# A decoder layer on one core: transposed query and key projections for pairs of segments, scores in rows of 32, and the shared expert's down products waiting part by part

## The chip, the cores and the metric

The kernel runs on one core of a Trainium2 chip. The metric is the device time of one execution in microseconds (us), lower being better. The kernel before takes 1518.81 us, the median of three runs (1513.79 to 1522.55). One further execution was profiled; it took 1529.66 us, and its recorded span is 1527.6 us.

## The reference, cut to what matters

The input `x` is 4 batches of 1024 tokens with 256 features. One layer does three things, each followed by a residual sum and a layer norm: self-attention within segments of 128 tokens, cross-attention to 77 context tokens, and a mixture of eight experts with one shared expert.

```
# self-attention, 16 heads of 64, segments of 128 tokens, 16 memory slots per head
x = seq * rsqrt(mean(seq*seq) + eps) * g
q, k, v = split(x @ w_qkv.T)
q, k = rope(q), rope(k)            # pairs of features turned by the token's angle
k, v = concat(memory, k), concat(memory, v)
scores = q @ k.T * 64**-0.5, causal mask, softmax over 144 keys
out = (attn @ v) @ w_out.T
x = layernorm(x + out)
# cross-attention, 16 heads of 16, then x = layernorm(x + ...)
# experts: top 2 of 8, plus for every token
so = (silu(x @ sw_gate) * (x @ sw_up)) @ sw_down      # inner width 352
x = layernorm(x + routed + sigmoid(x @ shared_gate_w.T) * so)
```

All is computed in float32 accuracy. The large products are done in float16 with each operand split into a high and a low part, three matmuls for one (`PASSES`).

## The kernel before

The program is one launch with two parts. `self_attention` works through 32 segments (two of them are called a pair below, an even one and the odd one after it) and, mixed between their steps, the cross-attention of the tile of 512 tokens (4 segments) that is complete. `experts` follows with the last tile's cross-attention, the routed experts for two groups of tokens and the shared expert.

The order of the work is written out by hand. Every engine walks through the same list of steps and does its own part of each, so an instruction that waits holds up everything behind it on that engine. The list for a segment `s` is a string, `ORDER`; `BEFORE` is the list ahead of the first segment. A small letter with a number is a step of segment `s` or of the next, a capital letter is a step of segment `s - 1`:

- `x`: transpose 128 tokens of `x` (TensorE), copy out the high part (ScalarE) and the low part (VectorE).
- `p`: project 512 output columns. Tokens are the rows of the result. `p0` to `p3` are queries and keys: VectorE multiplies by cosine and sine (L1230 to L1233) and GpSimd adds the two (L1044). `p4` and `p5` are values, copied out by ScalarE. `g` scales the angles by the segment's rms factor (L1199).
- `r`: four transposes of the turned queries or keys of eight heads (L1116), copied out by ScalarE (L1349, L1353), so that a head's 64 features lie on partitions.
- `s`: for four heads, two matmuls that write the causal mask (L1128) and four that add the scores (L1132), with the features of one head on partitions 0 to 63 and of another on 64 to 127. VectorE takes the minimum (L1238), ScalarE four exponentials (L1361).
- `n`: reciprocal (VectorE, L1246) and normalising (GpSimd, L1053). `t`: four transposes of probabilities (L1139), copied out by ScalarE (L1371). `m`: one transpose of the memory's probabilities (L1143, L1367).
- `a`: probabilities times values for all 16 heads (L1153, L1162); it waits for all copies of `t` and `m`. ScalarE (L1376) and VectorE (L1251) split the result. `y`: half of the output projection (L1171, L1260).

PSUM is a ring of eight banks that the steps take in the order of the list; a step waits until its bank was read out.

In the experts' part, `shared_steps` lists the shared expert for a tile `j`: `up` for three parts of the inner width (L1573: six gate and six up matmuls each), `hi` that splits a hidden part (ScalarE L1745, VectorE L1660), and `down` twice (L1583, 18 matmuls each). `down` waits for the last `hi` of the tile. In the second group this list is interleaved with gathers of the routed results (GpSimd L1542), their sums (VectorE L1701) and the final norms.

Of the kernel before, what the change touches and what calls it, by code (L numbers as in the profile page):

```python
# [7 lines left out]
F16 = mybir.dt.float16  # L8
# [5 lines left out]
P = 128  # L14
# [33 lines left out]
RMS_SCALE = QKV_X * QKV_W  # L48
# [7 lines left out]
BEFORE = "w0 x0 x1 g w1 p0 w2 p1 w3 p2 r0 w4 p3 r1 w5 p4 r2 p5 r3 wo x0 x1".split()  # L56
ORDER = "g0 T2 s0 p0 n0 p1 T3 M1 s1 p2 r0 n1 A0 s2 t0 r1 p3 Y0 n2 t1 m0 s3 r2 p4 Y1 x0 n3 p5 x1 r3".split()


def segment_steps(s):  # L60


    if s < 0:
        first = True
        for step in BEFORE:
            kind, k = step[0], step[1:]
            if kind == "w":
                yield ("w", len(CHUNKS) if k == "o" else int(k))
            elif kind == "g":
                yield ("gain", 0)  # L70
            elif kind == "x":
                yield ("x", 0 if first else 1, int(k))
                first = first and k == "0"
            else:
                yield (kind, 0, int(k))
        return
    for step in ORDER:
        kind, k = step[0], int(step[1:])
        n = {"x": s + 2, "p": s + 1, "r": s + 1, "g": s + 1}.get(kind, s - 1 if kind.isupper() else s)
        if 0 <= n < SEGS:  # L80
            yield ("gain", n) if kind == "g" else (kind.lower(), n, k)
# [171 lines left out]
USES = {kind: 1 for kind in "x p r t m y ck cv cb tx cq cs ca cw to co t2 cr kp".split()}  # L253
USES["a"] = USES["cs"] = USES["s"] = 2
# [628 lines left out]
def self_attention(nc, c):  # L883
# [6 lines left out]
    with ExitStack() as ctx:  # L890
# [38 lines left out]
        pmT = sb("mem_probs_transposed", [P, 2, SEG])  # L929
        sums = sb("probs_sum", [P, H])  # L930
# [6 lines left out]
        rope_in = [sem("rope_in0"), sem("rope_in1")]  # L937
# [14 lines left out]
        s_rope = sem("rope_scaled_ready")  # L952
# [12 lines left out]
        SMALL = 16 * 8  # L965
# [4 lines left out]
        def _(sp):  # L970

            rw.credit(sp)
            sp.sem_inc(s_roped, 1)

            def load(T):

                if T >= 3:
# [875 lines left out]
```

## Time and profile before

| what | value |
|---|---|
| median of three runs | 1518.81 us |
| profiled execution | 1529.66 us, span 1527.6 us |
| TensorE matmul busy | 1393.8 us, 91% |
| VectorE, ScalarE, GpSimd busy | 827.7, 830.9, 667.5 us |
| first score matmul (start of segment 0) | 41.7 us |
| last `a` step of self-attention | 1045 us |
| mean granted TensorE clock | 0.959 |

A group row gives line, engine, operation, names, shapes and count, then busy time in us, the mean ns of one instruction, and the engine's idle time before them with what ended it. Matmuls overlap in the pipeline, so the mean duration of one is longer than the time that it takes from the stream; the distance from one start to the next start in a timeline is the better price.

### The profile page before, as it was taken

Reading aid. Unit: us, or ns where it says so; the run is one execution under the profiler, and the core shown is the slowest. Engines: PE = TensorE matmul, PEld = TensorE weight load, DVE = VectorE, ACT = ScalarE, POOL = GpSimd, SP = SyncE. Lnnn points to the kernel's source line nnn. Section 1 sums busy time; section 2 is a strip of 40 time slices with the busy share of each in tenths; the row PEclk is TensorE's granted clock in tenths of the full one; section 3 lists DMA queues with packets and bytes.
Section 4 is the critical chain, followed back from the end, with each engine's and each line's share of the span. In section 5 each row is a group of like instructions: output and inputs, shape, how many; then the busy total and the mean of one; then the engine's idle time right before and its main releaser. Section 6 shows DMA issues by size and latency. Waiting matters only on the chain. (4 is left out here: it accounts for less than half of the span.)

```text
span 1527.6 us, 30199 instructions
## 1 busy us (share of the span) xinstructions
PE 1393.8 (91%) x10360; PEld 992.4 (65%) x10360; DVE 827.7 (54%) x2103; ACT 830.9 (54%) x2365; POOL 667.5 (44%) x744
## 2 busy tenths in 40 slices
PE   3899999999999999989989999998988899999965
PEld 1566677677767667755766776685566677776633
DVE  4555564665655566475635657543543544555354
ACT  4566665765566666645646656654534344445422
POOL 2455564554464455445435545432641350431172
PEclk9999999999999999979998999999999999999987
DMA  7081101101300210110011002004752452453241
GB/s 209 1 274 46 42 22 54 35 22 42 101 21 21 69 42 22 54 37 22 21 54 35 21 32 74 12 1 135 247 173 67 151 182 83 138 159 111 90 128 55
DMA packets 100639, 118.59 MB, mean 78 GB/s; under 512 B 17942, under 2 KB 88899, under 8 KB 100496
## 3 DMA queue, kind: packets, MB, share of 16 engines
q1 hardware_dynamic: 80480, 75.80, 15.7%
q10 hardware_dynamic: 13872, 24.09, 4.8%
q0 software_dynamic: 6144, 16.79, 3.5%
q8 instruction: 91, 1.49, 0.4%
q14 instruction: 52, 0.43, 0.1%
HBM read 64.61 MB, written 52.04 MB: 76 GB/s over the span
## 5 line engine op out<-in xcount | busy, mean ns | idle before, releaser
L1110 PE MATMUL ps_work<-w_qkv_split,x_transposed_split 128*128 128x512 f16 x1152 | 287.7, 391 | 14.9 <-DVE x_transposed_split L1218 8.9
L1361 ACT ACTIVATE probs<-ps_work,score_bias 128x144 f32<-128x144 f32 x512 | 187.8, 380 | 148.9 <-DVE score_bias L1238 148.9
L1044 POOL TENSOR_TENSOR roped<-rot_cos,rot_sin 128x512 f32<-128x512 f32 x128 | 165.7, 1295 | 143.5 <-DVE rot_sin L1233 143.4
L1053 POOL TENSOR_TENSOR probs<-probs,sum_reciprocal 128x512 f32<-128x512 f32 x128 | 137.7, 1076 | 139.0 <-DVE sum_reciprocal L1246 138.9
L1110 PEld LDWEIGHTS ps_work<-w_qkv_split,x_transposed_split 128*128 128x128 f16 x1152 | 110.3, 100 | 134.8 <-issue 34.9
L1230 DVE TENSOR_TENSOR rot_cos<-ps_work,rope_scaled 128x512 f32<-128x512 f32 x128 | 87.7, 685 | 84.9 <-PE ps_work L1110 72.0
L1238 DVE TENSOR_REDUCE score_bias<-ps_work 128x2 f32<-128x288 f32 x256 | 104.4, 449 | 52.9 <-PE ps_work L1132 52.1
L1542 POOL DMA_INDIRECT x_scores<-values_by_expert,pair_place x64 | 63.7, 996 | 144.9 <-DMA values_by_expert<-pairs_out 98.1
L1646 DVE SCALAR_TENSOR_TENSOR silu_gate<-ps_m,silu_gate 128x352 f32<-128x352 f32 (+2 forms) x102 | 57.3, 562 | 117.2 <-PE ps_m L1610 71.7
L541 POOL TENSOR_TENSOR x_scores<-x_scores,x_max 128x1232 f32<-128x1232 f32 x32 | 72.0, 2249 | 99.5 <-DVE x_max L726 99.4
L1361 ACT ACTIVATION_READ_ACCUMULATOR probs<-ps_work,score_bias 128x1 f32 x512 | 104.7, 204 | 0.0
L1371 ACT COPY probs_transposed<-ps_work 128x512 f32<-128x512 f32 x128 | 76.1, 595 | 45.0 <-PE ps_work L1139 42.3
L1629 PE MATMUL ps_m<-w_down_split,x_then_y 128*128 (+1 forms) x702 | 90.5, 274 | 9.8 <-DVE pairs_transposed_split L1679 9.1
L1132 PE MATMUL ps_work<-k_transposed,q_transposed 64*128 64x144 f32 x1024 | 98.8, 312 | 0.0
L1171 PE MATMUL ps_work<-w_out_split,ads_out_transposed_split 128*128 128x256 f16 x768 | 97.3, 278 | 0.0
L1171 PEld LDWEIGHTS ps_work<-w_out_split,ads_out_transposed_split 128*128 128x128 f16 x768 | 76.5, 100 | 24.6 <-issue 4.5
L1610 PE MATMUL ps_m<-w_gate_split,pairs_transposed_split 128*128 x468 | 85.6, 320 | 6.5 <-ACT pairs_out L1771 5.9
L1732 ACT ACTIVATE silu_gate<-ps_m 128x352 f32<-128x352 f32 (+2 forms) x102 | 50.3, 494 | 75.6 <-PE ps_m L1610 39.9
L1132 PEld LDWEIGHTS ps_work<-k_transposed,q_transposed 64*128 64x128 f32 x1024 | 71.0, 188 | 31.0 <-issue 31.0
L1529 POOL DMA_INDIRECT tokens_by_expert<-x_to_scatter,pair_place x64 | 63.5, 992 | 57.9 <-DVE tile_expert L822 31.1
L1067 POOL TENSOR_TENSOR expert_weights_split<-expert_weights,expert_weights_split 128x768 f16<-128x768 f32 x27 | 44.4, 1644 | 99.8 <-ACT expert_weights L1335 99.8
L1610 PE MATMUL ps_m<-w_up_split,pairs_transposed_split 128*128 x468 | 85.0, 319 | 1.4 <-DVE x_then_y L1688 1.4
(224 smaller groups left out, 2989.9 us busy)
## 6 DMA issues: line engine op xcount, KB each, us to landing
expert_split<-expert_weights_split ACTq DMA_DIRECT2D x27, 384.0 KB, 2.6
tokens_by_expert<-zero_rows SPq DMA_DIRECT2D x2, 4992.0 KB, 26.0
x_then_y<-tokens_by_expert SPq DMA_DIRECT2D x78, 128.0 KB
values_by_expert<-pairs_out SPq DMA_DIRECT2D x78, 128.0 KB
x_then_y<-in_x SPq DMA_DIRECT2D x8, 512.0 KB, 4.0
x_rows<-x_heads_then_x SPq DMA_DIRECT2D x8, 512.0 KB, 4.9
x_split_rows<-x_transposed_split SPq DMA_DIRECT2D x8, 512.0 KB, 2.8
acc<-x_rows SPq DMA_DIRECT2D x8, 512.0 KB, 5.3
```

Source lines behind the costliest of these rows:

```text
L541: pool.tensor_tensor(x, x, bcast(c.mx[:, t % 2, :].rearrange("p (g h) -> p g h", g=KD), 3, NCTX), ALU.subtract).then_inc(c.s_sub, 1)
L1044: pool.tensor_tensor(roped[:, k, :, :].rearrange("p h (s j) -> p s h j", s=2), rot_a[:, k % 2, :].rearrange("p (s h j) -> p s h j", s=2, h=8),
L1053: pool.tensor_tensor(prob[:, heads, 0:SEG], prob[:, heads, 0:SEG], bcast(rc[:, heads], 2, SEG), ALU.mult).then_inc(s_norm, 1)
L1110: ins = pe.matmul(at, xT[:, s % 2, zx, h, :], wqkv[:, zw, h, ch * 512:(ch + 1) * 512], start=(h == 0 and z == 0), stop=(h == KD - 1 and z ...
L1132: ins = pe.matmul(out[z][:, p * NK:(p + 1) * NK], qT[half, cur, 2 * k + p, :], kt[half, cur, 2 * k + p, :], start=False, stop=(p == 1))
L1171: ins = pe.matmul(at[:, 0:D], oT[:, zo, 4 * k + j, :], wo[:, zw, 4 * (j // 2) + 2 * k + j % 2, :], start=(j == 0 and z == 0), stop=(j == 3 ...
L1230: dve.tensor_tensor(rot_a[:, k % 2, :].rearrange("p (q j) -> p q j", q=16), at.rearrange("p (q j) -> p q j", q=16), bcast(cos, 1, 16), ALU ...
L1238: dve.tensor_reduce(nm[:, 4 * k:4 * k + 4].rearrange("p (h z) -> p z h", z=2)[:, z, :], c.slot(use + z)[:, 0:2 * NK].rearrange("p (h k) -> ...
L1361: ins = act.activation(prob[:, head, :], c.slot(use + z)[:, p * NK:(p + 1) * NK], ACT.Exp, bias=nm[:, head:head + 1], scale=-1.0, accum_ou ...
L1371: act.copy(pT[:, 4 * k:4 * k + 4, :], at.rearrange("p (h t) -> p h t", h=4)).then_inc(drained, 1)
L1610: ins = pe.matmul(ps_m[:, u % 4, 0:I], xq[:, q % 2, zx, k, :], w_e, start=(k == 0 and p == 0), stop=(k == KD - 1 and p == 2))
L1629: ins = pe.matmul(at[:, 0:D], hQ[0:m, q % 2, zh, n * P:(n + 1) * P], w_t, start=(n == 0 and p == 0), stop=(n == len(IT) - 1 and p == 2))
```

## The change

Queries and keys are now projected transposed, for a pair of segments at once. A step `q` (8 for a pair) has the weights as the stationary operand and 256 tokens as the moving one: 12 matmuls with 256 columns instead of 6 with 512. Its result has features on partitions: of four heads, 32 features each in the first half of the bank and the other 32 in the second half. VectorE turns them with angles that are laid out by token (`cos_sin_by_token`), and GpSimd's sum is written straight into `q_rotated` and `k_rotated`. The steps `r` and `g` are gone. The angles are loaded once, by 8 DMAs that repeat 32 rows four times, transposed by 16 matmuls and copied by ScalarE (`c`). Since the rms factor no longer sits in the angles, `x` is scaled ahead of its transpose by ScalarE (`u`).

A score step has eight heads: four mask matmuls, then 16 score matmuls on 32 partitions each, two per head, into four banks. Its minima and exponentials come in two halves, `s` and `e`. There are two lists of steps now, `EVEN` and `ODD`; all eight `q` of the next pair stand in the odd segment. In the shared expert, `up` of the next tile now stands twice ahead of `down`, and `down` waits for each hidden part by itself.

```diff
-BEFORE = "w0 x0 x1 g w1 p0 w2 p1 w3 p2 r0 w4 p3 r1 w5 p4 r2 p5 r3 wo x0 x1".split()
-ORDER = "g0 T2 s0 p0 n0 p1 T3 M1 s1 p2 r0 n1 A0 s2 t0 r1 p3 Y0 n2 t1 m0 s3 r2 p4 Y1 x0 n3 p5 x1 r3".split()
+BEFORE = "c0 c1 c2 c3 u0 u1 w0 x0 x1 x2 x3 w1 q0 q1 q2 w2 q3 w3 q4 w4 q5 q6 w5 q7 v0 v1 wo".split()
+EVEN = "s0 T2 e0 T3 M1 A0 n0 v0 n1 Y0 s1 v1 e1 Y1 u0 t0 n2 u1 t1 n3 m0 x0 x1 x2 x3".split()
+ODD = "s0 T2 e0 q0 T3 q1 M1 A0 n0 q2 n1 Y0 q3 s1 q4 e1 Y1 q5 v0 n2 t0 q6 n3 t1 q7 m0 v1".split()
...
-    pieces = [[("up", tiles[0], 0)]]
+    pieces = [[("up", tiles[0], 0)], [("up", tiles[0], 1)]]
     for j in tiles:
-        pieces += [[("up", j, 1), ("hi", j, 0)], [("up", j, 2), ("hi", j, 1)],
-                   [("hi", j, 2)] + ([("split_rows", j + 2)] if j + 2 in tiles and j > 0 else [])]
-        pieces += ([[("up", j + 1, 0)]] if j != tiles[-1] else []) + [[("down", j, 0)], [("down", j, 1)]]
+        pieces += [[("up", j, 2), ("hi", j, 0)],
+                   [("hi", j, 1), ("hi", j, 2)] + ([("split_rows", j + 2)] if j + 2 in tiles and j > 0 else [])]
+        pieces += ([[("up", j + 1, 0)], [("up", j + 1, 1)]] if j != tiles[-1] else []) + [[("down", j, 0)], [("down", j, 1)]]
...
+            for u in range(2):
+                for r in range(4):
+                    sp.dma_start(rope[:, :, u, r, :], dram["rope"][0:TB * TT, u, :].rearrange("(n p) j -> p n j", p=P)).then_inc(s_angles, 16)
...
+                    for u in range(2):
+                        cols = slice(first + u * 256, first + u * 256 + P)
                         for h in range(KD):
+                            for z, (zw, zx) in enumerate(PASSES):
+                                ins = pe.matmul(at[:, u * 256:(u + 1) * 256], wqkv[:, zw, h, cols], xT[:, r % 2, zx, h, :],
...
+                    pe.wait_ge(s_roped, s // 2 * 8 + 4 * k + 4)
+                    out = [c.slot(use + e) for e in range(4)]
+                    for e in range(4):
+                        pe.matmul(out[e][:, 0:2 * NK], identb[:, :], cmask[:, :, :], start=True, stop=False)
+                    for j in range(2):
+                        for u in range(2):
+                            for e in range(4):
+                                own = slice(32 * e, 32 * e + 32)
+                                ins = pe.matmul(out[e][:, j * NK:(j + 1) * NK], qT[own, cur, u, 2 * k + j, :],
+                                                kt[own, cur, u, 2 * k + j, :], start=False, stop=(j == 1 and u == 1))
...
-                    pe.wait_ge(s_hlo, LO["hi", j, len(IT) - 1] + 1)
                     pe.wait_ge(*rm.free(use))
-                    for t in (2 * u, 2 * u + 1):
-                        for n, (m0, m) in enumerate(IT):
+                    for n, (m0, m) in enumerate(IT):
+                        pe.wait_ge(s_hlo, LO["hi", j, n] + 1)
+                        for t in (2 * u, 2 * u + 1):
```

On TensorE, in the kernel before, the stretch that ends with the `a` step in the second segment (L1110 is a projection, L1116 the transposes of queries and keys):

```order
L1128 MATMUL ps_work<-causal_mask,identity_bf 128x288 x2
L1132 MATMUL ps_work<-k_transposed,q_transposed 128x144 x4
L1110 MATMUL ps_work<-w_qkv_split,x_transposed_split 128x512 x12
L1139 MATMUL ps_work<-identity,probs 128x128 x4
L1143 MATMUL ps_work<-identity,mem_probs 128x128
L1128 MATMUL ps_work<-causal_mask,identity_bf 128x288 x2
L1132 MATMUL ps_work<-k_transposed,q_transposed 128x144 x4
L1110 MATMUL ps_work<-w_qkv_split,x_transposed_split 128x512 x6
L1116 MATMUL ps_work<-identity,roped 128x128 x4
L1153 MATMUL ps_work<-mem_probs_transposed,mem_v_blocks 128x128 x8
L1162 MATMUL ps_work<-probs_transposed,values 64x128 x16
```

The stretch that does the same work in an even segment of the changed kernel (L1147 masks, L1152 scores, L1159 transposes of probabilities, L1173 and L1182 the `a` step, L1136 the values, L1191 the output projection):

```order
L1147 MATMUL ps_work<-causal_mask,identity_bf 128x288 x4
L1152 MATMUL ps_work<-k_rotated,q_rotated 128x144 x16
L1159 MATMUL ps_work<-identity,probs 128x128 x8
L1163 MATMUL ps_work<-identity,mem_probs 128x128
L1173 MATMUL ps_work<-mem_probs_transposed,mem_v_blocks 128x128 x8
L1182 MATMUL ps_work<-probs_transposed,values 64x128 x16
L1136 MATMUL ps_work<-w_qkv_split,x_transposed_split 128x512 x6
L1191 MATMUL ps_work<-w_out_split,heads_out_transposed_split 128x256 x12
```

Between the scores and the `a` step there were 18 projection matmuls, four transposes and a second score step; in an even segment there are only nine transposes now.

On ScalarE, the first rows of the changed kernel after the weights' DMAs (L1360 copies the angles, L1368 scales `x`, L1328 makes the high part of the weights; before, L1311 was the first after the squares):

```order
L1340 ACTIVATE x_squared,mean_square<-x_then_y 128x256 x4
L1360 ACTIVATE cos_sin_by_token<-ps_work 128x2x256 x4
L1368 ACTIVATE x_normed<-x_then_y,rms_reciprocal 128x256 x2
L1328 ACTIVATE w_qkv_split<-x_probs_transposed,rms_gain_scaled 128x512 x2
L1356 ACTIVATE x_transposed_split<-ps_work 128x128 x4
```

The copies of the angles, and with them the DMAs of the angles, now stand ahead of the first weights.

## Rows read from the trace of the kernel before

**Rows 1.** The page, busy time of each engine.
```profile
PE 1393.8 (91%) x10360; PEld 992.4 (65%) x10360; DVE 827.7 (54%) x2103; ACT 830.9 (54%) x2365; POOL 667.5 (44%) x744
```

**Rows 2.** Stretches: engines' busy us (count), granted clock, DMA share, GB/s.
```profile
68.00:90.00 22.00, 21.47 (x184) 14.93 (x182) 11.63 (x31) 13.99 (x51) 9.73 (x12) 1.00 0.23 76
200.00:400.00 200.00, 192.20 (x1514) 140.07 (x1513) 112.17 (x287) 126.81 (x377) 99.52 (x108) 0.98 0.15 49
```

**Rows 3.** Groups by line: TensorE's mask, score and query/key transposes.
```profile
L1132 PE MATMUL ps_work<-k_transposed,q_transposed 64*128 64x144 f32 x1024 | 98.8, 312 | 0.0
L1116 PE MATMUL ps_work<-identity,roped 128*128 128x128 f32 x512 | 80.1, 280 | 0.0
L1128 PE MATMUL ps_work<-causal_mask,identity_bf 128*128 128x288 bf16 x256 | 53.3, 290 | 19.5 <-ACT k_transposed L1349 9.6 <-issue 5.1 <-ACT probs L1361 3.9
```

**Rows 4.** Timeline of TensorE: start us, us, then as above.
```profile
402.97 1.47 PE L1171 MATMUL ps_work<-w_out_split,ads_out_transposed_split 128*128 128x256 f16 x12
404.28 1.47 PE L566 MATMUL ps_work<-ctx_transposed,xw_k 128*128 128x77 f32 x8
...
415.20 0.60 PE L1139 MATMUL ps_work<-identity,probs 128*128 128x128 f32 x4
415.64 0.27 PE L1143 MATMUL ps_work<-identity,mem_probs 128*128 128x128 f32 x1
415.75 0.41 PE L1128 MATMUL ps_work<-causal_mask,identity_bf 128*128 128x288 bf16 x2
416.09 0.76 PE L1132 MATMUL ps_work<-k_transposed,q_transposed 64*128 64x144 f32 x8
416.78 1.47 PE L1110 MATMUL ps_work<-w_qkv_split,x_transposed_split 128*128 128x512 f16 x6
418.09 0.60 PE L1116 MATMUL ps_work<-identity,roped 128*128 128x128 f32 x4
```

**Rows 5.** Timelines of TensorE, VectorE and ScalarE, from scores to exponentials and copies.
```profile
93.96 0.76 PE L1132 MATMUL ps_work<-k_transposed,q_transposed 64*128 64x144 f32 x8
94.96 0.81 DVE L1238 TENSOR_REDUCE score_bias<-ps_work 128x2 f32<-128x288 f32 x2
95.45 0.38 ACT L1361 ACTIVATE probs<-ps_work,score_bias 128x144 f32<-128x144 f32 x1 [1.12 <-DVE score_bias L1238]
95.82 0.37 ACT L1361 ACTIVATE probs<-ps_work,score_bias 128x144 f32<-128x144 f32 x1
...
74.52 0.60 ACT L1371 COPY probs_transposed<-ps_work 128x512 f32<-128x512 f32 x1
74.99 0.62 ACT L1349 COPY k_transposed<-ps_work 128x512 f32<-128x512 f32 x1
76.94 0.27 ACT L1367 COPY mem_probs_transposed<-ps_work 128x128 f32<-128x128 f32 x1
```

**Rows 6.** Timelines of the start: angles' DMA issue, first weights, mask.
```profile
2.66 0.51 SPq L983 DMA_DIRECT2D rope_tile<-in_rope  x1
13.40 1.32 ACT L1311 ACTIVATE w_qkv_split<-x_probs_transposed,rms_gain_scaled 128x512 f16<-128x512 f32 x2
41.17 0.23 DVE L1214 TENSOR_SCALAR causal_mask<-causal_mask 128x288 bf16<-128x288 bf16 x1
```

**Rows 7.** DMA issues: count, KB each, us to landing.
```profile
k_transposed<-in_mem_k SPq DMA_DIRECT2D x4, 32.0 KB, 3.1
```

**Rows 8.** Groups by line: VectorE's turning of queries and keys.
```profile
L1230 DVE TENSOR_TENSOR rot_cos<-ps_work,rope_scaled 128x512 f32<-128x512 f32 x128 | 87.7, 685 | 84.9 <-PE ps_work L1110 72.0 <-issue 12.8
L1232 DVE TENSOR_TENSOR rot_sin<-ps_work,rope_scaled 128x256 f32<-128x256 f32 x128 | 53.0, 414 | 0.0
```

**Rows 9.** The tail: waits, a timeline row, and a stretch with its clock.
```profile
PE ps_m L1583 <- DVE hidden_shared L1660: 12.3, 4, 3.7
1457.50 5.63 PE L1583 MATMUL ps_m<-shared_down_split,hidden_shared 128*128 128x256 f16 x36 [3.67 <-DVE hidden_shared L1660]
1450.00:1460.00 10.00, 6.33 (x30) 3.44 (x29) 7.17 (x14) 2.31 (x4) 7.56 (x9) 0.86 0.48 147
```

More of the change, by code:

```diff
@@ L47 @@
 QKV_X, QKV_W, OUT_X, OUT_W = 16.0, 64.0, 16.0, 64.0
[L48 to L57 removed]
+BEFORE = "c0 c1 c2 c3 u0 u1 w0 x0 x1 x2 x3 w1 q0 q1 q2 w2 q3 w3 q4 w4 q5 q6 w5 q7 v0 v1 wo".split()
+EVEN = "s0 T2 e0 T3 M1 A0 n0 v0 n1 Y0 s1 v1 e1 Y1 u0 t0 n2 u1 t1 n3 m0 x0 x1 x2 x3".split()
+ODD = "s0 T2 e0 q0 T3 q1 M1 A0 n0 q2 n1 Y0 q3 s1 q4 e1 Y1 q5 v0 n2 t0 q6 n3 t1 q7 m0 v1".split()
 def segment_steps(s):
[L63 to L81, printed above, removed]
+    for step in BEFORE if s < 0 else (EVEN, ODD)[s % 2]:
+        kind, k = step[0], step[1:]
+        if kind == "w":
+            yield ("w", len(CHUNKS) if k == "o" else int(k))
+            continue
+        k, pair = int(k), s // 2 + 1
+        if kind == "c":
+            yield ("c", 0, k)
+        elif kind in "ux":
+            n, k = (2 * pair + k, 0) if kind == "u" else (2 * pair + k // KD, k % KD)
+            if n < SEGS:
+                yield (kind, n, k)
+        elif kind == "q":
+            if 2 * pair < SEGS:
+                yield ("q", pair, k)
+        else:
+            n = s + 1 if kind == "v" else s - 1 if kind.isupper() else s
+            if 0 <= n < SEGS:
+                yield (kind.lower(), n, k)
 CONTEXT = "ck . cv . cb0 . cb1 . cb2 . cb3 .".split()
@@ L133, in attention_steps @@
     work = [("load", 0), ("ss", 0, 0), ("ss", 0, 1), ("ss", 0, 2), ("ss", 0, 3)]
-    for step in segment_steps(-1):
-        work += [("sr", 0), step] if step[0] == "gain" else [step]
+    work += [("sr", 0)] + list(segment_steps(-1))
     own = []
@@ new lines, in _ @@
+                    own = slice(2 * r % (TB * NB) * SEG, 2 * r % (TB * NB) * SEG + 2 * SEG)
+                    cos, sin = angles[:, 0, own], angles[:, 1, own]
+                    t, a, b = (at_.rearrange("p (u t) -> p u t", u=2) for at_ in (at, rot_a[:, i % 2, :], rot_b[:, i % 2, :]))
+                    scale = (-SCALE, 1.0)[k % 2]
+                    dve.scalar_tensor_tensor(out=a, in0=t, scalar=scale, in1=bcast(cos, 1, 2), op0=ALU.mult, op1=ALU.mult)
+                    dve.scalar_tensor_tensor(out=b[:, 0], in0=t[:, 1], scalar=-scale, in1=sin, op0=ALU.mult, op1=ALU.mult)
@@ new lines, in _ @@
+                if kind in "se":
+                    s, k = step[1:]
+                    use = USE["s", s, k]
+                    for e in (0, 1) if kind == "s" else (2, 3):
+                        act.wait_ge(s_bias, (s * 2 + k) * 4 + e + 1)
+                        for j in range(2):
+                            own = 8 * k + 4 * (e // 2) + 2 * j + e % 2
+                            ins = act.activation(prob[:, own, :], c.slot(use + e)[:, j * NK:(j + 1) * NK], ACT.Exp,
+                                                 bias=nm[:, own:own + 1], scale=-1.0, accum_out=sums[:, own:own + 1])
+                        ins.then_inc(rw.drained[(use + e) % c.slots], 1)
```

206 lines of the change are left out of this document (98 added, 108 removed).

## The prediction, made before the changed kernel was run

> **What bounds the kernel now.** I read the page's busy times first: TensorE is busy 91% of the span, no other engine over 54% [rows 1]. A share over the whole span says little, so I went to stretches next. In self-attention alone (68 to 90 us, about one segment) TensorE is busy 21.5 of 22 us, ScalarE 14.0 and VectorE 11.6; with cross-attention mixed in, TensorE is busy 192 of 200 us [rows 2]. So from the first segment to the last TensorE's stream is the bound, and the price of an edit there is start to start in its timeline [rows 4]. Who ends TensorE's few waits is in the group row of the mask: 19.5 us over 128 steps, of which 5.1 are the start [rows 3]. The start (41.7 us) and the tail are chains through several engines and were read apart [rows 6, 9].
>
> **TensorE, work removed.** (1) The transposes L1116 go: 512, in 128 fours [rows 3]. Four transposes take 0.44 us (L1139 to L1143, 415.20 to 415.64 [rows 4]). Four of the groups lie in the start; 124 x 0.44 = 54.6 us less. (2) A segment's 24 query/key matmuls with 512 columns become 48 with 256. Six of the first take 1.31 us (416.78 to 418.09), twelve of the second kind also 1.31 (L1171, 402.97 to 404.28) [rows 4]: nothing. But segments 0 and 1 get theirs in the start, where before only segment 0 did: one segment's 4 x 1.31 = 5.2 us leave the stream; the start pays for them below. (3) Scores. A step with four heads takes 0.34 for two masks and 0.69 for its scores (415.75, 416.09, 416.78 [rows 4]). In the trace each f32 matmul is two records (1024 for 512 [rows 3]), and two row groups of 64 run at once, so 8 records are 4 rounds. A round is 144 columns passed twice, 0.12 us at 2.4 GHz, granted clock near 1.00 [rows 2]; 4 x 0.12 = 0.48, and 0.21 is a fixed cost of the step. The new step, for eight heads, has 32 records. If four row groups of 32 run at once, as two of 64 do, that is 8 rounds: 0.98 + 0.21 = 1.18. Its masks: 0.34 + 2 x 0.12 = 0.58. Together 1.76 against 2 x 1.03 = 2.06: 0.30 less, 64 times, 19.2 us. No row shows groups of 32, so the ends are 8 rounds and, if only two run at once, 16 rounds (+0.98 a step, +62.5 us). I take 8: the nearest row has its groups fully in parallel. Sum of (1) to (3): -79.0 us.
>
> The Trainium skill ("TensorE: Matmul & The Clock Gate", section "Measured speedup vs the span model") gives 3.07x, not 4x, for four row groups with 32 rows and 512 columns. No row here shows it. By it the scores of a step would be longer by a third, and the whole sum smaller by some 19 us; that is a rival below.
>
> **TensorE, waits added.** In the old order, 18 projection matmuls, four transposes and another score step stood between scores and the `a` step. In an even segment only nine transposes stand there now. What must happen meanwhile on ScalarE is eight exponentials, two copies of `t` and one of `m`, one after the other, because `T2` is copied between `s` and `e` and `T3` and `M1` after `e`. From the start of the step: masks 0.58, then scores; before, the reduction came 1.00 after the scores' start, that is 0.52 after the rounds [rows 5]; now 0.58 + 0.98 + 0.52 = 2.08. The first exponential follows 0.49 later, at 2.57; eight at 0.37, two copies at 0.47 and one at 0.27 (all [rows 5]) take 4.2; `a` can begin at 6.8. TensorE has 1.76 + 2 x 0.44 + 0.11 = 2.75 us of work in that time. A stall of 4.0 us. Behind the waiting `a` stand `v0`, `Y0` and the next scores, so nothing moves ahead of it. Two even segments (2 and 4) have no cross-attention between: 2 x 4.0. In the other 13 the order puts 6 to 20 matmuls of cross-attention into the gap, 14 in the mean, at 0.11 us or a little more each (0.44 for four), about 1.9 us in all; some of that work's copies go to ScalarE in the same stretch, for which I put 0.5 back: 13 x 2.6. Sum +42 us; bounds 0 (cross-attention covers all) and 15 x 4.5 = 68. Odd segments have two `q` (2.6 us) more in that gap: 1.4 in three without cross-attention, 0.3 in 13: +8 (0 to 20). The waits that these replace are the 19.5 - 5.1 = 14.4 us before the mask [rows 3]; I take them off.
>
> **The clock.** In the tail a wait of 3.67 us is followed by a stretch with granted clock 0.86 over 10 us [rows 9], that is, some 3 us at 1.2 instead of 2.4 GHz: 1.4 us lost. I expect this behind 11 of the 15 even stalls: +15 us (0 to 30).
>
> **Start.** The angles come by 8 DMAs, each 0.51 us of SP's issue [rows 6], 8192 pieces of 128 bytes. The nearest row is the four loads of `mem_k`, 32 KB each in pieces of 64 bytes, 512 pieces in one: 3.1 us to landing [rows 7]. If such loads pass at one per 0.7 us, 8192 pieces need 11 us, beside the loads of the weights, which go on at the same time. Landed at 10 us at the earliest, 20 at the latest; I take 17, where before ScalarE began the weights at 13.4 [rows 6]. Then four copies at 0.5 to 0.6 and two scalings at 0.4 stand ahead: +3.1. So weights begin 6.7 us later (3 to 10). VectorE, whose negated mask ends the start at 41.2 [rows 6], gets four more turnings of 0.69 + 2 x 0.41 = 1.51 [rows 8], less some overlap, 5.6 with two small ones, but was idle for part of the start, which can take some of them. +9.4 us in all (3 to 16). The 20 small loads instead of 8 are on SP and needed only at the first score: nothing.
>
> **Other engines.** ScalarE loses 128 copies of 0.6 and gains 32 scalings of 0.4; VectorE loses `g`; GpSimd's sum is as large. Neither is late in an odd segment. None of this pays while TensorE is the bound, and in the even stalls it is not what ScalarE is doing: nothing.
>
> **Tail.** `down` waited 12.3 us in four places [rows 9]. One more `up` (2 x 1.3 us) stands ahead of three of them, and the part-by-part wait lets the first matmuls go. Up to about 1480 us, though, GpSimd's gathers are the chain, so the first two count little. I take -6 (0 to -12).
>
> **Sum.** -79.0 + 42 + 8 - 14.4 + 15 + 9.4 - 6 = -25 us. Against the profiled execution: 1529.7 - 25 = 1504.7 us. The median of the runs lies 10.9 us below the profiled execution, and I take the same difference off it: 1518.8 - 25 = 1494 us.
>
> **Rivals.**
> (A) Four row groups overlap only in part. 8 rounds become 10.4: 2.4 x 0.12 x 64 = +19 us, result 1513. For it: the four have to be loaded from one stream. Against: the two of 64 show no loss.
> (B) Slower: only two row groups of 32 run at once. One mechanism in L1152: 16 rounds, +62.5, result 1556. It decides from about 11 rounds on (each costs 64 x 0.12 = 7.8 us, and the gain is 25). Nothing in the rows excludes it.
> (C) The even stalls do not appear, since the cross-attention and ScalarE's lighter load cover them. -79 + 9.4 - 6 = -76, result 1443. Against: the dependence runs through ScalarE's own order.
> (D) Slower too: the stalls are near their upper ends with the clock down longer (68 + 20 + 30 instead of 42 + 8 + 15): +53, result 1547.
> (E) The down part does nothing: +6, inside the main case's own range.
>
> **Numbers.** Forecast -25 with its own range 1475 to 1512: chance 0.44. (A) 0.13, (B) 0.11, (C) 0.14, (D) 0.13, others 0.05. The range that holds 8 in 10 reaches from most of (C) to most of (D): 1452 to 1545. A measurement of this kernel tells about 0.5%, 7.6 us, from no change. Faster: main case nearly whole, (C), and a part of (A): 0.62. Same: 0.10. Slower: 0.28.
>
> **What would show it.** The transposes of queries and keys absent, and 1.76 us from the first mask to what follows the scores: (1) and (3) right; 2.0 or more there is (A), 2.7 is (B). Before L1173, in even segments, a wait of 2 to 4 us on ScalarE's copies; none is (C). Granted clock below 1.00 after them. The first score at 48 to 54 us instead of 41.7. Waits before `down` of under 4 us in all. I am wrong if odd segments show waits of several us, or if VectorE turns out to hold the stream there.

## The result and the profile after

The changed kernel takes 1626.1 us, the median of four runs (1622.4 to 1628.8), beside 1520.7 us for the kernel before on the same chip. The ratio is 1.0697, with a 95% interval of 1.0671 to 1.0723: slower by 7.0%. The forecast was 1494 us with a range from 1452 to 1545 us.

The busy times on the page of the changed kernel:

```profile
PE 1376.3 (85%) x11656; PEld 1054.8 (65%) x11656; DVE 800.5 (49%) x2071; ACT 776.5 (48%) x2273; POOL 663.7 (41%) x744
```

Two stretches of its trace (start and end, length, busy us of TensorE, its weight loads, VectorE, ScalarE and GpSimd with counts, granted clock, DMA share, GB/s). The first stretch runs from the first `a` step to the last, the second to the end of the span:

```profile
81.20:1143.40 1062.20, 919.94 (x8466) 727.64 (x8466) 531.96 (x1443) 543.79 (x1734) 483.19 (x536) 0.92 0.11 35
1143.40:1620.60 477.20, 414.39 (x2898) 297.85 (x2898) 234.46 (x563) 200.55 (x439) 159.77 (x179) 0.96 0.43 135
```

The same two stretches of the kernel before:

```profile
68.30:1045.20 976.90, 933.34 (x7253) 668.33 (x7252) 556.21 (x1470) 597.69 (x1830) 484.62 (x533) 0.97 0.14 47
1045.20:1527.60 482.40, 420.49 (x2898) 302.71 (x2898) 236.29 (x563) 200.76 (x439) 160.56 (x179) 0.94 0.42 134
```

Compared with [rows 1], TensorE's busy time is 17.5 us less and the span 93.0 us more. The rows divide the 93.0 us without remainder: the first `a` begins 12.9 us later (81.2 for 68.3), the stretch up to the last `a` is 85.3 us longer, and the rest is 5.2 us shorter. The middle one is the case. Three terms come out of its row:

- Idle time of TensorE is length less busy: 976.9 - 933.3 = 43.6 us before, 142.3 us after, 98.7 more.
- Time at the lower of the two clock levels, from the clock's records: 59.0 us before, 167.9 after. (The row gives it roughly: 2 x (1 - 0.92) x 1062 = 170.) Work done at half clock takes twice as long. Where TensorE was idle the lower clock costs nothing more, so only the part in which a matmul ran counts: 52.5 us before, 143.5 after. Half of it is lost: 26.3 and 71.8 us, 45.5 more.
- What is left, busy time less that loss, is the work at full clock: 907.1 before, 848.2 after, 58.9 less.

So the work that the change was to take away was taken away; 98.7 us of waiting and 45.5 us of clock were put on top. The following table carries the three terms for every kernel that was run, in us. Each is for the stretch between its own first and last `a` step, in the profiled execution; that of balanced took 1635.5 us, 10.6 above its median. All kernels from changed to far_apart but before_down have the same steps and should have the same work (filled_waits with its extra matmuls on top). The column has 840 to 852 for them, so a difference of some 10 us in it tells little.

| kernel | median, its ratio to before | idle | half clock, of it busy | work at full clock |
|---|---|---|---|---|
| before | 1520.7 | 43.6 | 59.0, 52.5 | 907.1 |
| changed | 1626.1, 1.0697 | 142.3 | 167.9, 143.5 | 848.2 |
| balanced | 1624.9, 1.0678 | 148.5 | 135.2, 123.7 | 852.2 |
| filled_waits | 1633.5, 1.0731 | 122.1 | 139.9, 123.8 | 892.1 |
| before_down | 1519.9, 1.0000 | 42.5 | 46.3, 42.8 | 907.3 |
| angles_later | 1621.0, 1.0655 | 138.0 | 185.5, 161.4 | 847.2 |
| copies_first | 1560.6, 1.0278 | 107.7 | 95.8, 86.7 | 849.3 |
| relisted | 1542.0, 1.0152 | 93.9 | 88.9, 78.2 | 845.4 |
| far_apart | 1496.2, 0.9858 | 62.5 | 95.6, 76.5 | 839.9 |
| before_apart | 1482.4, 0.9765 | 29.3 | 20.5, 19.3 | 897.2 |

Who ends the waits of the changed kernel is in its view of waits (engine, name and line waited at, releaser; us in total, times, longest):

```profile
PE ps_work L1173 <- ACT mem_probs_transposed L1387: 39.7, 28, 4.6
PE ps_work L1112 <- DMA probs_transposed<-in_rope: 21.5, 1, 21.5
PE ps_work L630 <- ACT x_probs_transposed L865: 16.2, 11, 2.4
PE ps_work L1107 <- ACT x_normed L1368: 15.9, 11, 2.8
PE ps_work L657 <- ACT x_heads_then_x L355: 11.9, 11, 2.6
PE ps_work L674 <- issue: 11.5, 5, 3.6
PE ps_work L610 <- ACT probs L1381: 9.2, 10, 3.5
```

The same view of the kernel before. There the masks waited (L1128), and not the `a` step; the lines of cross-attention have numbers lower by one, and the last row, of the shared expert, is used further below:

```profile
PE ps_work L1128 <- ACT k_transposed L1349: 9.6, 14, 1.8
PE ps_work L673 <- issue: 6.8, 5, 4.0
PE ps_work L656 <- ACT x_heads_then_x L354: 3.6, 4, 2.2
PE ps_work L629 <- ACT x_probs_transposed L864: 2.6, 4, 1.0
...
PE ps_m L1573 <- ACT silu_gate L1732: 5.2, 1, 5.2
```

The `a` step (L1173) holds 39.7 us. That is less than a third of the 142.3 us. L630 and L657 are steps of cross-attention, whose code the change does not touch, and they wait 28.1 us instead of 6.2; L610, also cross-attention, waits 9.2 us for a bank that ScalarE's exponentials release; L1107 waits for the new scaling of `x`, 11.9 of its 15.9 us inside the stretch.

One `a` step of an even segment, TensorE's timeline of the changed kernel (start, us, line, operation, names, count, the idle time before it and who ended it):

```profile
211.78 0.65 PE L1147 MATMUL ps_work<-causal_mask,identity_bf 128*128 128x288 bf16 x4
212.37 1.26 PE L1152 MATMUL ps_work<-k_rotated,q_rotated 32*128 32x144 f32 x32
213.56 0.65 PE L1159 MATMUL ps_work<-identity,probs 128*128 128x128 f32 x4
...
215.12 0.63 PE L618 MATMUL ps_work<-identity,x_scores 128*128 128x128 f32 x4
219.02 2.08 PE L1173 MATMUL ps_work<-mem_probs_transposed,mem_v_blocks 64*128 64x128 f32 x16 [3.28 <-ACT mem_probs_transposed L1387]
221.03 3.68 PE L1182 MATMUL ps_work<-probs_transposed,values 128*64 128x128 f32 x32
```

And ScalarE's timeline of the same stretch:

```profile
214.14 0.38 ACT L1381 ACTIVATE probs<-ps_work,score_bias 128x144 f32<-128x144 f32 x1 [1.56 <-DVE score_bias L1255]
...
217.13 0.42 ACT L1381 ACTIVATE probs<-ps_work,score_bias 128x144 f32<-128x144 f32 x1
...
217.48 0.63 ACT L865 COPY x_probs_transposed<-ps_work 128x512 f32<-128x512 f32 x1
217.95 0.66 ACT L1391 COPY probs_transposed<-ps_work 128x512 f32<-128x512 f32 x1
218.43 0.34 ACT L1387 COPY mem_probs_transposed<-ps_work 128x128 f32<-128x128 f32 x1
```

Three things stand in these rows. From the start of the masks to the step behind the scores it is 213.56 - 211.78 = 1.78 us, the 1.76 of the forecast. Eight exponentials, from 214.14 to 217.5, stand ahead of the copies that `a` needs, and TensorE has nothing left to do after 215.7. And the `a` step behind the wait then runs its two parts in 2.01 and 3.61 us (start to start), where in the run copies_first, shown below, the first takes 1.09: the engine came out of the wait at half clock. The longest wait at `a` in an odd segment is as long:

```profile
183.68 2.08 PE L1173 MATMUL ps_work<-mem_probs_transposed,mem_v_blocks 64*128 64x128 f32 x16 [3.96 <-ACT mem_probs_transposed L1387]
```

### The profile page after: what moved, and what is told of

Same layout as the page of the kernel before. It is cut to its first block and busy times, and to the rows that moved or that the text cites. A ratio compares the mean times of both kernels' runs of the same rounds, so it can differ in the third digit from the quotient of the medians.

```text
span 1620.6 us, 32749 instructions
## 1 busy us (share of the span) xinstructions
PE 1376.3 (85%) x11656; PEld 1054.8 (65%) x11656; DVE 800.5 (49%) x2071; ACT 776.5 (48%) x2273; POOL 663.7 (41%) x744
## 5 line engine op out<-in xcount | busy, mean ns | idle before, releaser
L1127 PE MATMUL ps_work<-x_transposed_split,w_qkv_split 128*128 128x256 f16 x1536 | 195.2, 279 | 12.4 <-ACT probs L1381 4.7
L1127 PEld LDWEIGHTS ps_work<-x_transposed_split,w_qkv_split 128*128 128x128 f16 x1536 | 151.1, 100 | 42.5 <-issue 14.4
L1052 POOL TENSOR_TENSOR q_rotated<-rot_cos,rot_sin 128x512 f32<-128x512 f32 x64 | 82.6, 1290 | 149.2 <-DVE rot_sin L1247 148.7
L1268 DVE SCALAR_TENSOR_TENSOR ads_out_transposed_split<-ps_work,ads_out_transposed_split 128x512 f16<-128x512 f32 x64 | 44.3, 692 | 187.0 <-ACT ads_out_transposed_split L1396 187.0
L1245 DVE SCALAR_TENSOR_TENSOR rot_cos<-ps_work,cos_sin_by_token 128x512 f32<-128x512 f32 x128 | 88.1, 688 | 94.6 <-PE ps_work L1127 93.1
L1667 DVE SCALAR_TENSOR_TENSOR silu_gate<-ps_m,silu_gate 128x352 f32<-128x352 f32 (+2 forms) x102 | 57.3, 562 | 112.5 <-PE ps_m L1631 68.6
L1052 POOL TENSOR_TENSOR k_rotated<-rot_cos,rot_sin 128x512 f32<-128x512 f32 x64 | 81.9, 1280 | 43.0 <-DVE rot_sin L1247 42.8
L630 PE MATMUL ps_work<-ctx_v_blocks,x_probs_transposed 128*128 128x136 f32 x560 | 79.5, 302 | 21.1 <-ACT x_probs_transposed L865 16.2
L1136 PE MATMUL ps_work<-w_qkv_split,x_transposed_split 128*128 128x512 f16 x384 | 95.3, 385 | 1.3 <-DVE w_qkv_split L1219 1.3
L1191 PE MATMUL ps_work<-w_out_split,ads_out_transposed_split 128*128 128x256 f16 x768 | 94.5, 273 | 0.6 <-DVE ads_out_transposed_split L1268 0.6
L1391 ACT COPY probs_transposed<-ps_work 128x512 f32<-128x512 f32 x128 | 77.0, 602 | 35.1 <-PE ps_work L1159 34.6
L630 PEld LDWEIGHTS ps_work<-ctx_v_blocks,x_probs_transposed 128*128 128x128 f32 x560 | 74.9, 209 | 26.4 <-issue 24.2
L1152 PE MATMUL ps_work<-k_rotated,q_rotated 32*128 32x144 f32 x2048 | 87.7, 312 | 0.0
## 6 DMA issues: line engine op xcount, KB each, us to landing
x_then_y<-tokens_by_expert SPq DMA_DIRECT2D x78, 128.0 KB
values_by_expert<-pairs_out SPq DMA_DIRECT2D x78, 128.0 KB, 1.7
```

What stands on the lines that cost most here:

```text
L630: ins = pe.matmul(at[:, g * OG:(g + 1) * OG], c.pT[:, t % 2, g * NCH + ch, :], c.vbd[:, g, ch, :], start=(ch == 0), stop=(ch == NCH - 1))
L1052: pool.tensor_tensor(dst.rearrange("p b u t -> p u b t"), rot_a[:, at, :].rearrange("p (u b t) -> p u b t", u=2, b=2), rot_b[:, at, :].rea ...
L1127: ins = pe.matmul(at[:, u * 256:(u + 1) * 256], wqkv[:, zw, h, cols], xT[:, r % 2, zx, h, :], start=(u == 0 and h == 0 and z == 0), stop=( ...
L1136: ins = pe.matmul(at, xT[:, s // 2 % 2, zx, h, own], wqkv[:, zw, h, (4 + k) * 512:(5 + k) * 512], start=(h == 0 and z == 0), stop=(h == KD ...
L1191: ins = pe.matmul(at[:, 0:D], oT[:, zo, 4 * k + j, :], wo[:, zw, 4 * (j // 2) + 2 * k + j % 2, :], start=(j == 0 and z == 0), stop=(j == 3 ...
L1245: dve.scalar_tensor_tensor(out=a, in0=t, scalar=scale, in1=bcast(cos, 1, 2), op0=ALU.mult, op1=ALU.mult)
```

## The experiments

**The down part alone.** The kernel before with only the new order of `shared_steps` and the part-by-part waits of `down`:

```diff
-        pieces += [[("up", j, 1), ("hi", j, 0)], [("up", j, 2), ("hi", j, 1)],
+        pieces += [[("up", j, 2), ("hi", j, 0)],
...
-                    pe.wait_ge(s_hlo, LO["hi", j, len(IT) - 1] + 1)
...
+                        pe.wait_ge(s_hlo, LO["hi", j, n] + 1)
```

> The kernel before with the second part of the change alone: the shared expert's list with up twice ahead of down, and down waiting part by part. Theory: the waits at down in the tail fall from 12.3 us to under 4, the stretch after self-attention gets 5 us shorter, total 1515 from 1520. Rival: the gathers hold the tail and the other waits grow as much; within 1 us of before.

Measured: 1519.9 us, ratio 1.0000 (0.9979 to 1.0021). No effect. Two rows of its view of waits, in the shared expert:

```profile
PE ps_m L1573 <- ACT silu_gate L1733: 9.7, 2, 8.1
PE ps_m L1583 <- DVE hidden_shared L1661: 5.3, 3, 2.3
```

The wait of `down` (L1583) fell from the 12.3 of [rows 9] to 5.3 us, but that of `up` (L1573) on the activation of ScalarE is 9.7 us, where the kernel before has 5.2. Most of the wait moved one step forward. The rival held: within the interval of 0.2% the part is neither the cause nor a help.

**The start.** The changed kernel with the angles' copies `c0` to `c3` behind the first weights:

```diff
-BEFORE = "c0 c1 c2 c3 u0 u1 w0 x0 x1 x2 x3 w1 q0 q1 q2 w2 q3 w3 q4 w4 q5 q6 w5 q7 v0 v1 wo".split()
+BEFORE = "u0 u1 w0 x0 x1 x2 x3 w1 c0 c1 c2 c3 q0 q1 q2 w2 q3 w3 q4 w4 q5 q6 w5 q7 v0 v1 wo".split()
```

> The changed kernel with the transposes and copies of the angles behind the first two weights instead of ahead of them. Theory: the angles land at 21.5 us and hold ScalarE, and through it the weights; moved, the first weights begin near 15 us, the first score starts at 50 to 53 us instead of 58.4, total 1618 to 1621. Rival: VectorE's chain sets the start and the angles are needed by it just as early; first score within 2 us, total 1624 to 1628.

Measured: 1621.0 us, ratio 1.0655 (1.0625 to 1.0685), 5 us better in the medians; the interval overlaps that of the changed kernel. TensorE's timeline in the start of the changed kernel, the transposes of the angles and the first masks:

```profile
21.48 3.65 PE L1112 MATMUL ps_work<-identity,probs_transposed 128*128 128x128 f32 x16 [21.48 <-DMA probs_transposed<-in_rope]
...
58.42 1.12 PE L1147 MATMUL ps_work<-causal_mask,identity_bf 128*128 128x288 bf16 x4 [5.16 <-DVE causal_mask L1226]
```

The same view with the angles' copies later:

```profile
16.44 1.08 PE L1107 MATMUL ps_work<-identity,x_normed 128*128 128x128 f32 x4 [16.44 <-ACT x_normed L1368]
21.48 3.65 PE L1112 MATMUL ps_work<-identity,probs_transposed 128*128 128x128 f32 x16 [3.95 <-DMA probs_transposed<-in_rope]
...
52.73 1.12 PE L1147 MATMUL ps_work<-causal_mask,identity_bf 128*128 128x288 bf16 x4 [5.16 <-DVE causal_mask L1226]
```

The angles land at 21.5 us in both. With the copies later, the transposes of `x` run at 16.4 us, ahead of the angles, and the masks start 5.7 us earlier. The two profiled executions have nearly the same span (1620.6 and 1620.2 us), since the stretch between the `a` steps is 3.7 us longer in this one. The start is a small part of the loss.

**Is it the uneven split?** All eight `q` steps stand in the odd segment, none in the even one. Here four of them are moved into the even segment, so that both kinds have four:

```diff
-BEFORE = "c0 c1 c2 c3 u0 u1 w0 x0 x1 x2 x3 w1 q0 q1 q2 w2 q3 w3 q4 w4 q5 q6 w5 q7 v0 v1 wo".split()
+BEFORE = "c0 c1 c2 c3 u0 u1 w0 x0 x1 x2 x3 w1 q0 q1 q2 w2 q3 w3 w4 w5 v0 v1 wo".split()
...
+            pair -= s >= 0 and s % 2 == 0
...
-EVEN = "s0 T2 e0 T3 M1 A0 n0 v0 n1 Y0 s1 v1 e1 Y1 u0 t0 n2 u1 t1 n3 m0 x0 x1 x2 x3".split()
+EVEN = "s0 T2 e0 q4 T3 q5 M1 A0 n0 q6 n1 Y0 q7 v0 Y1 s1 u0 v1 e1 u1 t0 n2 t1 n3 m0 x0 x1 x2 x3".split()
+ODD = "s0 T2 e0 q0 T3 q1 M1 A0 n0 v0 n1 Y0 s1 q2 e1 Y1 q3 t0 n2 v1 t1 n3 m0".split()
```

> The changed kernel with four of a pair's eight query/key projections in its own even segment (those of heads 8 to 15, ahead of the second score step) and four in the odd segment before. Nothing is added or removed. Theory U (uneven segments: in the changed kernel TensorE waits because an even segment has too few projections between its dependent steps, and the clock falls behind each wait): the waits in self-attention fall from 142 us to near the 44 of the kernel before, the time at the lower clock from 168 us to near 60, the a step waits under 15 us in all; total 1440 to 1490. Rival S (score steps of eight heads hold four banks and put eight exponentials in a row, wherever the projections stand): waits stay above 100 us and the total above 1560.

Measured: 1624.9 us, ratio 1.0678 (1.0654 to 1.0701), the same as the changed kernel. Its view of waits, with line numbers higher by one (L1148 is the mask, L1174 the `a` step):

```profile
PE ps_work L1148 <- POOL k_rotated L1053: 38.7, 22, 3.9
PE ps_work L1174 <- ACT mem_probs_transposed L1388: 26.5, 20, 4.4
PE ps_work L631 <- ACT x_probs_transposed L866: 14.5, 9, 2.7
```

The wait at `a` falls by 13 us, and a new one of 38.7 us stands at the masks: the last `q` of a pair now is made just ahead of the scores that read it (only `v0` and `Y1` stand between), and VectorE and GpSimd have too little time to turn it. Theory U's numbers failed and rival S's held. That does not clear the uneven split, since filling one distance emptied another; it shows that splitting the `q` steps evenly in this way gains nothing. Rival S is asked again below.

**What does a wait cost beyond its length?** 24 matmuls whose result is overwritten stand ahead of `a` in every even segment, so that TensorE is busy where it had waited:

```diff
+                    if s % 2 == 1:
+                        for _ in range(24):
+                            pe.matmul(c.slot(use)[:, 0:256], wqkv[:, 0, 0, 0:P], xT[:, (s + 1) // 2 % 2, 0, 0, :], start=True, stop=True)
                     for g in range(2):
                         pe.wait_ge(*rw.done(USE["m", s, g]))
```

> The changed kernel with 24 extra matmuls (256 columns, 2.6 us at full clock) ahead of the wait of each a step in an even segment; their result is overwritten. They lie where TensorE waited 39 us in all before. Theory C (the waits cost twice, since the clock falls behind them): the time at the lower clock drops by a third or more of its 168 us and the total falls by 10 to 25 us, although work was added. Rival N (the clock follows something else, or its loss lies beside other waits): the total stays within 5 us or rises by up to 10, where the extra matmuls outlast the wait.

Measured: 1633.5 us, ratio 1.0731 (1.0698 to 1.0764), 7.4 us above the changed kernel, with overlapping intervals. Idle time falls by 20.2 us and half-clock time by 28.0 us, of which TensorE had been busy for 19.7. So 9.9 us of clock came back with 20 us of waiting removed, a price of 0.5 us for each us of wait; the changed kernel against the one before gives 45.5 / 98.7 = 0.46. The work rose by 43.9 us (384 added matmuls at 0.109 us are 41.9), more than both gains together. The total is inside rival N's bounds, and theory C's third of the half-clock time was not reached; that filled waits give back some clock holds. Most of the half-clock time stayed, and so did most of the waits.

**One edit of the order.** The copies that `a` needs go ahead of the exponentials in the even list. Nothing else moves:

```diff
-EVEN = "s0 T2 e0 T3 M1 A0 n0 v0 n1 Y0 s1 v1 e1 Y1 u0 t0 n2 u1 t1 n3 m0 x0 x1 x2 x3".split()
+EVEN = "T2 T3 M1 s0 e0 A0 n0 v0 n1 Y0 s1 v1 e1 Y1 u0 t0 n2 u1 t1 n3 m0 x0 x1 x2 x3".split()
```

> The changed kernel with one edit: in the even segments' list the steps T2, T3 and M1 stand ahead of s0, so that ScalarE makes the copies which `a` reads before it comes to the exponentials of eight heads, and not behind them. Nothing else moves and no work is added. Theory D (too little work of TensorE stands between a thing's order and its use; the waits at `a` in even segments are behind ScalarE's exponentials): the 39 us of waits at `a` mostly go (under 12 left), the half-clock time after them falls with them by 30 us or more, and the whole is 1540 to 1585 us, ratio 1.015 to 1.045. Theory S (the eight-head score step is what costs, by the four of eight banks that it holds and its exponentials in a row, wherever `a` stands): the wait moves to the next step that wants ScalarE or a bank, and the whole stays above 1600 us, ratio over 1.055.

Measured: 1560.6 us, ratio 1.0278 (1.0241 to 1.0315). Three names in a list are worth 65.5 us of the 105.4. TensorE's timeline for the `a` step that waited 3.28 us above, in this kernel:

```profile
206.73 0.65 PE L1147 MATMUL ps_work<-causal_mask,identity_bf 128*128 128x288 bf16 x4
207.31 1.26 PE L1152 MATMUL ps_work<-k_rotated,q_rotated 32*128 32x144 f32 x32
208.50 0.66 PE L618 MATMUL ps_work<-identity,x_scores 128*128 128x128 f32 x4
209.09 1.16 PE L1173 MATMUL ps_work<-mem_probs_transposed,mem_v_blocks 64*128 64x128 f32 x16
210.18 1.97 PE L1182 MATMUL ps_work<-probs_transposed,values 128*64 128x128 f32 x32
```

Its stretch from the first `a` to the last:

```profile
81.50:1081.90 1000.40, 892.67 (x8464) 698.23 (x8464) 531.22 (x1443) 541.86 (x1734) 482.69 (x536) 0.95 0.11 37
```

Its longest waits on TensorE after the one in the start:

```profile
PE ps_work L1173 <- ACT mem_probs_transposed L1387: 17.7, 15, 3.3
PE ps_work L657 <- ACT x_heads_then_x L355: 17.2, 15, 3.5
PE ps_work L1107 <- ACT x_normed L1368: 15.9, 11, 2.8
```

`a` begins as soon as the matmuls ahead of it are issued, and at full clock: 1.09 us for its first part, where it had 2.01. Waits at L1173 fall from 39.7 to 17.7 us; those left are, but for 1.0 us, in the odd segments, whose list was not touched. Theory D's bound for them, 12 us, was too low for that reason; its time held, and theory S's did not. Half-clock time falls by 72.1 us, of it 56.8 busy: 28.4 us of clock came back with 34.6 us of idle time.

**Both lists.** In the even segments the second score step comes earlier; in the odd ones a third `q` stands ahead of `M1` and `A0`:

```diff
+EVEN = "T2 T3 M1 s0 e0 A0 n0 n1 v0 Y0 s1 e1 Y1 u0 v1 t0 n2 t1 u1 m0 x0 x1 x2 n3 x3".split()
+ODD = "s0 T2 e0 T3 q0 q1 q2 M1 n0 A0 n1 Y0 q3 s1 q4 e1 Y1 q5 n2 v0 t0 n3 q6 v1 t1 m0 q7".split()
```

> The changed kernel with both lists in another order. EVEN: T2 T3 M1 s0 e0 A0 n0 n1 v0 Y0 s1 e1 Y1 u0 v1 t0 n2 t1 u1 m0 x0 x1 x2 n3 x3. ODD: s0 T2 e0 T3 q0 q1 q2 M1 n0 A0 n1 Y0 q3 s1 q4 e1 Y1 q5 n2 v0 t0 n3 q6 v1 t1 m0 q7. Same steps, same work; in the odd segments M1, n0 and A0 stand later, behind a third step of queries, and in the even ones the second score step stands earlier ahead of u0 and v1. Theory D: the waits of self-attention fall below 70 us (142 now) and the whole is 1500 to 1560 us, below the run with the one edit. Theory S: waits stay above 110 us and the whole above 1590.

Measured: 1542.0 us, ratio 1.0152 (1.0106 to 1.0198). The time is inside theory D's range; its waits, 93.9 us, lie between the two theories' bounds. The waits at `a` behind ScalarE's copies are gone but for 4.2 us, and the largest left are at the transposes of the scaled `x` (L1107), 21.2 us of the stretch.

**Everything farther apart.** All three lists, with the start of angles_later:

```diff
+BEFORE = "u0 u1 w0 x0 x1 x2 x3 w1 c0 c1 c2 c3 q0 q1 q2 w2 q3 w3 q4 w4 q5 q6 w5 q7 v0 v1 wo".split()
+EVEN = "M1 T2 T3 s0 e0 A0 v0 n0 s1 n1 v1 e1 Y0 u0 t0 u1 Y1 n2 n3 x0 x1 x2 x3 m0 t1".split()
+ODD = "T2 M1 s0 e0 q0 T3 q1 q2 A0 q3 n0 s1 n1 e1 Y0 q4 q5 Y1 n2 n3 q6 t0 t1 v0 m0 q7 v1".split()
```

> The changed kernel with all three lists in another order, so that more of TensorE's work lies between a thing's making and its use. Before the first segment the two pieces of the queries' and keys' weights come first as in the run angles_later. EVEN: M1 T2 T3 s0 e0 A0 v0 n0 s1 n1 v1 e1 Y0 u0 t0 u1 Y1 n2 n3 x0 x1 x2 x3 m0 t1. ODD: T2 M1 s0 e0 q0 T3 q1 q2 A0 q3 n0 s1 n1 e1 Y0 q4 q5 Y1 n2 n3 q6 t0 t1 v0 m0 q7 v1. In both the copies that `a` reads stand ahead of the exponentials, `a` stands behind more steps, and the second score step stands earlier than the first half's `Y`. Theory D (order and distance are the whole of the 100 us): the waits of self-attention fall under 60 us, half-clock time under 75 us, the whole is 1480 to 1525 us, ratio 0.975 to 1.003, so the change's saved 68 us of TensorE work come out at last. Theory S (eight heads a step have a cost that no order takes away): the whole stays above 1535 us, where the relisted run is.

Measured: 1496.2 us, ratio 0.9858 (0.9821 to 0.9895): faster than the kernel before by 1.4%, with the same steps as the changed kernel. Theory D's time held, and theory S's did not; a smaller cost of eight heads a step is not excluded by it. One wait in its timeline of TensorE:

```profile
277.46 0.50 PE L1107 MATMUL ps_work<-identity,x_normed 128*128 128x128 f32 x2 [1.92 <-ACT x_normed L1368]
```

Its stretch from the first `a` to the last, and the 20 us around that wait in two stretches:

```profile
74.40:1015.00 940.60, 878.14 (x8455) 697.04 (x8454) 535.38 (x1439) 540.18 (x1731) 484.10 (x535) 0.95 0.12 39
...
268.00:278.00 10.00, 7.61 (x81) 5.80 (x81) 6.20 (x20) 7.24 (x29) 4.07 (x6) 0.98 0.13 53
278.00:288.00 10.00, 7.19 (x54) 5.04 (x53) 5.73 (x27) 4.96 (x16) 4.40 (x9) 0.50 0.24 80
```

Idle time is 62.5 us, 80 us less than in the changed kernel and just above the 60 of theory D. Half-clock time is 95.6 us, above its 75. The rows show one place that it comes from: TensorE was idle for 2.4 of the first 10 us, and after that the clock was at its lower level for the whole of the next 10 us, and TensorE was idle for 2.8 of them. Work of 7.2 us at half clock is 3.6 us lost.

Lists spread a little further still were not timed: in them a write of VectorE to a name of cross-attention, `x_recip`, had nothing that orders it behind the read before it. Whether more distance gives more stays open.

**The order alone, without the change.** The last run asks what the comparison hides: the kernel before, with its own list spread by the same thought.

```diff
-ORDER = "g0 T2 s0 p0 n0 p1 T3 M1 s1 p2 r0 n1 A0 s2 t0 r1 p3 Y0 n2 t1 m0 s3 r2 p4 Y1 x0 n3 p5 x1 r3".split()
+ORDER = "g0 T2 s0 p0 M1 T3 s1 n0 p1 s2 A0 n1 r0 p2 p3 r1 t0 Y0 n2 t1 s3 r2 m0 p4 Y1 n3 x0 p5 x1 r3".split()
```

> The kernel before, without any part of the change, with its own list in another order by the same thought as far_apart: ORDER = g0 T2 s0 p0 M1 T3 s1 n0 p1 s2 A0 n1 r0 p2 p3 r1 t0 Y0 n2 t1 s3 r2 m0 p4 Y1 n3 x0 p5 x1 r3. Same work as before. It asks whether what far_apart won over the kernel before (21.8 us) is the change's saved TensorE work or only the reordering. Theory W (it is the saved work: before has 43.6 us of idle time of TensorE in self-attention and 59.0 us at half clock, so an order can give it back at most 73 us, and far more than a third of that is not to be had): ratio 0.985 to 1.000 (1497 to 1520 us), above far_apart. Rival O (the order is worth more than the change): ratio below 0.980, under 1490 us, below far_apart.

Measured: 1482.4 us, ratio 0.9765 (0.9730 to 0.9800). The rival O held: the order is worth more than the change, and this is the fastest kernel of the study. Its stretch from the first `a` to the last, and the one from 200 to 400 us, which in [rows 2] has 192.20 us of TensorE at a clock of 0.98:

```profile
67.00:1003.20 936.20, 906.87 (x7254) 657.76 (x7253) 555.49 (x1470) 593.99 (x1828) 481.95 (x535) 0.99 0.15 49
...
200.00:400.00 200.00, 193.34 (x1542) 141.60 (x1541) 118.47 (x308) 126.53 (x388) 100.23 (x110) 0.99 0.15 48
```

Against far_apart, span against span (1494.4 and 1481.1 us): the changed kernel starts 7.4 us later, is idle 33.1 us more, loses 28.6 more to the clock, saves 57.3 of work and is 1.5 longer in the rest. That makes the 13.3 us. The saved work is real also here, and is more than used up.

## Why the prediction was wrong

- **Work removed, -79.0 us: the two large terms right, small ones missed.** The transposes of queries and keys are gone, and 32 records of four row groups take 1.19 us from start to start (212.37 to 213.56), where 8 rounds had given 1.18. The work at full clock fell by 58.9 us within the stretch; the 5.2 of the segment that moves into the start lie ahead of it. With each matmul counted up to the next one's start, at full clock, the transposes L1116 gave 56.2 us, and masks and scores 17.7 (61 steps, 0.29 each for 0.30). The projections took 5.4 us more and the other lines 9.6 more, where the forecast had nothing; why is open. Rivals A and B fall. The ratio of 3.07 for four row groups in the Trainium skill ("TensorE: Matmul & The Clock Gate", section "Measured speedup vs the span model"), which would have made the step longer, was not seen: the measurement of this shape decides.
- **Waits at `a`, +42 and +8 us: the mechanism right, the sum 10 us high, the split not right.** The two even stalls without cross-attention were 3.77 and 3.27 us, for 4.0. In the trace the even lists have 23.8 us and the odd ones 15.9, together 39.7 for the forecast's 50. Several even ones were only 0.55: cross-attention covered more of them than I counted. The odd ones were forecast at 8 us, none above 1.4; one was 3.96 and one 3.10, which is the sign of being wrong that the prediction named.
- **Waits elsewhere, taken as none: this is the step that failed.** The sum took idle time up by 42 + 8 - 14.4 = 36 us, and it rose by 98.7. Of the missing 63 us, L630 and L657 hold 22, L1107 12, L610 9, L674 5, by the views above; the rest is in smaller waits. I had followed the one dependence that the diff showed, scores to `a`, and counted cross-attention only as cover for it. But its own copies go through the same ScalarE, behind the same eight exponentials (`x_probs_transposed` in the row at 217.48), and its consumers on TensorE have less work ahead of them. For L657, L1107, L610 and L674 that is argued from the releaser in the view, which is ScalarE for all but L674. Of the other engines I wrote "None of this pays while TensorE is the bound". Their order paid.
- **The clock, +15 us: the sign right, the size not.** It was 45.5. The forecast charged 1.4 us to 11 stalls, taking only the stalls at `a`. Over two thirds of the waits (102.6 of 142.3 us) were not in its list, and the 10 us at the lower level behind one wait in far_apart cost 3.6 us, not 1.4.
- **Start, +9.4 us: too low.** The first masks came at 58.4 us, for 41.7 before and 48 to 54 forecast: the angles landed at 21.5, not at 17, which angles_later confirms. The eight issues on SP took 14.6 us together, for 0.51 each in the forecast (the row is below). By the first `a` step 12.9 us were left of it; the second segment's query and key projections, 5.2 us by the forecast's price, are then already made.
- **Tail, -6 us: the size came out by luck, the mechanism did not.** The rest is 5.2 us shorter, but TensorE's idle time in it is 62.8 us for 61.9 before (length less busy in the rows of the second stretch). What fell is the time in which it was busy at half clock, from 42.3 to 26.4 us: 7.9 us less lost to the clock, and 1.8 more work. before_down alone shows no gain: most of the wait moved from `down` to `up`. So rival E's condition held.
- **The rivals.** D had the right name, stalls and clock, but was priced from the same short list of stalls, and stopped at 1547. None of the rivals asked who else waits behind eight exponentials in a row.

By the terms: -58.9 of work, +98.7 idle, +45.5 clock, +12.9 start, -5.2 rest make +93.0, the difference of the spans. That the order is behind most of the idle time and the clock is shown: 65.5 us went with three names in one list, 130 us with three lists. That it is behind all of it is not: with both kernels spread, the changed one still has 33.1 us more idle time and 28.6 more of clock. What stays open: why far_apart keeps 1.5 us of half clock for each us of idle time and before_apart only 0.7. No run separated the new matmuls' shapes from the place of the waits. Nor are the two spread lists shown to be the best of their kernels, so that the change loses some 13 us to before_apart is shown for these two lists only.

## What to carry to other kernels

In a list that every engine walks in order, work taken from the bound engine is also distance taken from between every producer and its consumer. Before pricing such a change, count for each wait, also in code that the diff does not touch, what the bound engine has left to do while the producer's queue runs. And compare a new version with the old one only after both orders were spread: here the order was worth 35 us to the kernel before (2.35%), and 130 us to the changed one, its start included.

## What the runs showed of the hardware

- Four f32 matmuls with 32 rows, 128 columns of weights and 144 moving columns ran fully beside each other: 32 records in 1.19 us from start to start, as forecast from eight rounds.
- A wait costs more than itself. Over 98.7 us of added idle time the loss by clock was 45.5 us, and taking 34.6 us of idle time away gave back 28.4 us of clock in copies_first.
- The eight DMAs of the angles, 128.0 KB each in pieces of 128 bytes, landed at 21.5 us beside the loads of the weights, wherever their copies stood in the list. Their issues alone held SP for 14.6 us, where eight at the 0.51 of [rows 6] are 4.1:

```profile
2.60 14.62 SPq L990 DMA_DIRECT2D probs_transposed<-in_rope  x8
...
probs_transposed<-in_rope SPq DMA_DIRECT2D x8, 128.0 KB, 7.3
```
